# Message sums of a graph layer: three bf16 pieces and two fetched tiles against two float32r pieces and four fetched tiles

**Profile.** One profiled execution on the slowest core, in us unless ns is written; L12 is line 12 of the kernel. 1 busy time (PEld: TensorE's weight loads), 2 busy tenths in 40 slices (PEclk: granted clock), 3 DMA queues, 4 the chain that ended last, 5 costly groups with the idle time before them and its releaser, 6 DMA issues.

```text
span 3562.4 us, 64347 instructions
## 1 busy us (share of the span) xinstructions
PE 3187.2 (89%) x20040; PEld 1823.5 (51%) x20040; DVE 2896.8 (81%) x8886; ACT 999.1 (28%) x1689; POOL 2663.7 (75%) x1764
## 2 busy tenths in 40 slices
PE   4899999999999999999999999976788888899996
PEld 3566666666666666666666666642222222322222
DVE  6688888888888888888888888868677775877886
ACT  3111111111111111111111111133455554233433
POOL 2288888888888888888888888861787888476874
PEclk7999999999999999999999999987899999999998
DMA  8633333333333333333333333315545452232320
GB/s 311 247 49 50 45 44 50 50 50 49 50 44 45 49 50 50 49 50 46 44 49 50 50 49 50 39 2 151 151 127 150 129 151 75 78 89 76 89 64 9
DMA packets 265753, 271.38 MB, mean 76 GB/s; under 512 B 145252, under 2 KB 224717, under 8 KB 265673
## 3 DMA queue, kind: packets, MB, share of 16 engines
q1 hardware_dynamic: 90905, 163.09, 15.3%
q0 software_dynamic: 131712, 19.76, 12.7%
q10 hardware_dynamic: 43056, 87.49, 8.0%
HBM read 189.11 MB, written 81.07 MB: 76 GB/s over the span
## 4 chain that ended last, share of the span: by engine, by line
POOL 47%; PE 19%; issue 17%; DVE 6%; DMA 5%; ACT 3%; SPq 3%; POOLq 1%; DVEq 0%
POOL edge_counts L486 27%; POOL nodes_and_gaps L477 14%; PE PS L1404 6%; PE PS L1427 6%; DMA edge_counts<-small 4%; POOL scores L541 4%; PE PS L1436 3%; SPq L366 2%; POOL counts_and_logs L524 1%; DVE scores L1142 1%; DVE PS L1153 1%; DVE counts_and_logs L1128 1%; PE PS L1416 1%; DMA edge_counts<-counts_and_logs 1%; ACT scores L729 1%
## 5 line engine op out<-in xcount | busy, mean ns | idle before, releaser
L1303 PE MATMUL PS<-scores 128*128 128x320 bf16 x11760 | 1707.2, 303 | 132.5 <-DVE scores L974 69.1
L1303 PEld LDWEIGHTS PS<-scores 128*128 128x128 bf16 x11760 | 1156.9, 99 | 664.4 <-DVE scores L974 160.5
L486 POOL DMA_INDIRECT edge_counts<-small x752 | 1211.6, 1611 | 282.0 <-issue 282.0
L541 POOL TENSOR_TENSOR scores<-scores,max_of_targets 125x896 f32<-125x896 f32 x335 | 701.5, 2140 | 191.4 <-ACT max_of_targets L724 142.0
L477 POOL DMA_INDIRECT nodes_and_gaps<-xj_rows,small x588 | 580.9, 988 | 242.4 <-issue 162.8
L974 DVE TENSOR_SCALAR scores<-scores,small 128x192 bf16<-128x192 bf16 x3136 | 748.2, 304 | 3.5
L889 DVE SCALAR_TENSOR_TENSOR scores<-scores,small,PS 128x512 bf16<-128x512 f32 x784 | 573.0, 731 | 0.0
L1142 DVE TENSOR_TENSOR scores<-PS,counts_and_logs 125x896 f32<-125x896 f32 x350 | 377.8, 1082 | 204.0 <-PE PS L1404 76.9
L624 ACT ACTIVATE scores<-nodes_and_gaps 128x512 bf16<-128x512 f32 x98 | 61.7, 630 | 1403.6 <-DVE nodes_and_gaps L952 929.8
L729 ACT ACTIVATE scores<-scores 125x896 f32<-125x896 f32 x350 | 329.9, 948 | 372.8 <-POOL scores L541 365.9
L1404 PE MATMUL PS<-q_features,k_features 64*125 64x448 f32 x1400 | 371.1, 612 | 68.0 <-DVE scores L1142 65.1
(11 more groups left out here) (192 smaller groups left out, 2124.0 us busy)
## 6 DMA issues: line engine op xcount, KB each, us to landing
counts_and_logs<-edge_counts SPq DMA_DIRECT2D x70, 980.0 KB
scores<-tile_keys ACTq DMA_DIRECT2D x96, 512.0 KB
edge_counts<-counts_and_logs SPq DMA_DIRECT2D x50, 766.0 KB
edge_counts<-counts_and_logs SPq DMA_DIRECT2D x35, 980.0 KB
running_max<-fetch_targets ACTq DMA_DIRECT2D x48, 312.5 KB
max_of_targets<-fetch_targets ACTq DMA_DIRECT2D x48, 312.5 KB
edge_counts<-small POOLq DMA_INDIRECT x752
nodes_and_gaps<-xj_rows,small POOLq DMA_INDIRECT x588
```

The costliest lines, as they stand in the source:

```text
L486: pool.indirect_dma_start(cnt_dram, bass.IndirectOffsetOnAxis(ap=index[:, s:s + 1], axis=0), value[:, s:s + 1], None, compute_op=ALU.add). ...
L541: nc.gpsimd.tensor_tensor(t, t, MB, ALU.subtract).then_inc(sem("shifted"), 1)
L1303: ins = nc.tensor.matmul(PS[:, b, 0:HI * F], onehot[:, s, b * P:b * P + 128], spread[:, s, i].rearrange("p h f -> p (h f)"), start=first a ...
```

**Old kernel.**

- median of 3 runs: 3560.23 us (3559.5 to 3569.17)
- span of the profiled execution: 3562.4 us, mean granted TensorE clock 0.958
- PE busy: 3187.2 us (89%), 20040 matmuls
- DVE busy: 2896.8 us (81%)
- POOL busy: 2663.7 us (75%)
- ACT busy: 999.1 us (28%)

**Task.**

```python
xa = ssp(x)                               # softplus minus log 2
g = f_ij @ W_att.T                        # a filter for each edge, from 16 edge features
x_i = ssp(xa @ W_i.T + b_i)
x_j = ssp(xa @ W_j.T + b_j)
msg = x_j[idx_j] * g                      # idx_j = dst
m = x_i + segment_sum(msg, idx_i)         # idx_i = src
...                                       # three residual blocks, layernorm, two attention layers
```

**Patch.**

- The table rows and the messages are cut into two float32r pieces instead of three bf16 pieces; one-hots and spread pieces are float32r too. To make room the `scores` slots are split into two tensors, and the edge loop's buffers lie under the second.
- Four tiles of eight (2, 3, 6, 7) are fetched by matmuls, four by indirect DMA. Target one-hots are double buffered and made at steps 0, 1, 5 and 6 of VectorE's loop over tiles; the fetches stand ahead of the sums of tiles 0 to 3; VectorE takes them at steps 4 to 7. All fetches use one PSUM bank.
- ScalarE spreads four fifths, VectorE one.
- The filter matmul moves ahead of tile 0, the transposition of edge features one group earlier.

```diff
-FETCHED = (G // 2 - 1, G - 1)
+FETCHED = (2, 3, 6, 7)
+MATCHED_AT = (0, 1, 5, 6)
+FETCHED_AT = (0, 1, 2, 3)
+TAKEN_AT = (4, 5, 6, 7)
+TURNED_AT = 5
-PIECES = 3
-VHI = HI - 1
+PIECES = 2
+BY_VECTOR = (0,)
+BY_SCALAR = (1, 2, 3, 4)
...
-        T = sb("scores", SLOTS * HEADS * D)
+            TOt = below("target_onehots", 2 * 5 * EP)
+            TBt = below("row_table", 5 * PIECES * HI * F)
+            EOt = below("source_onehots", G * LOW)
+            ESt = below("spread_pieces", G * PIECES * HI * F)
+        T2 = sb("late_scores", (SLOTS - EARLY_SLOTS) * HEADS * D)
+        T = sb("scores", EARLY_SLOTS * HEADS * D)
...
 # ScalarE
-            def edge_group(g, last):
+            def edge_group(g, u, late, last):
                 act.wait_ge(sem("messages"), g + 1)
-                nc.scalar.activation(pieces[:, 0, :], msg, ACT.Copy).then_inc(sem("piece1"), 1)
-                act.wait_ge(sem("left1"), g + 1)
-                nc.scalar.activation(pieces[:, 1, :], left, ACT.Copy).then_inc(sem("piece2"), 1)
-                act.wait_ge(sem("piece3"), g + 1)
+                nc.scalar.activation(pieces[:, 0, :].bitcast(f32r), msg, ACT.Copy).then_inc(sem("high_piece"), 1)
+                act.wait_ge(sem("low_piece"), g + 1)
                 for s in range(G):
...
-                    nc.scalar.activation(last_fifth[:, s], pieces[:, :, s * F:(s + 1) * F], ACT.Copy, scale=hi_is[:, VHI, s:s + 1]
-                                         ).then_inc(sem("last_fifth_spread"), 1)
+                    for h in BY_SCALAR:
+                        nc.scalar.activation(spread_pieces[:, s, :, h, :], pieces[:, :, s * F:(s + 1) * F], ACT.Copy, scale=hi_is[:, h, s:s + 1]
+                                             ).then_inc(sem("spread_by_scalar"), 1)
...
 # VectorE
             def match_target(g, f, u, k):
-                dve.wait_ge(sem(f"targets_loaded{u}"), 16 * (k + 1))
-                if not isinstance(g, int) or g:
-                    dve.wait_ge(sem("rows_in_psum"), NF * g)
-                nc.vector.tensor_scalar(target_oh[:, 5 * f:5 * f + 5, :].rearrange("p c e -> p (c e)"),
-                                        target_rows[u][:, f * 5 * EP:(f + 1) * 5 * EP], lane[0:P], None, ALU.is_equal
+                dve.wait_ge(sem(f"targets_loaded{u}"), 16 * NF // 2 * (k + 1))
+                if not isinstance(g, int) or g or f > 1:
+                    dve.wait_ge(sem("rows_in_psum"), NF * g + f - 1)
+                nc.vector.tensor_scalar(target_oh[:, f % 2], target_rows[u][f], lane[0:P], None, ALU.is_equal
                                         ).then_inc(sem("target_matched"), 1)
...
-                nc.vector.tensor_tensor(left, msg, pieces[:, 0, :], ALU.subtract).then_inc(sem("left1"), 1)
+                nc.vector.tensor_tensor(pieces[:, 1, :].bitcast(f32r), msg, pieces[:, 0, :], ALU.subtract).then_inc(sem("low_piece"), 1)
                 for s in range(2, 4):
                     match_low(g, s, first)
-                dve.wait_ge(sem("left1"), g + 1)
-                dve.wait_ge(sem("piece2"), g + 1)
-                nc.vector.tensor_tensor(pieces[:, 2, :], left, pieces[:, 1, :], ALU.subtract).then_inc(sem("piece3"), 1)
-                dve.wait_ge(sem("piece3"), g + 1)
+                dve.wait_ge(sem("low_piece"), g + 1)
                 for s in range(G):
                     if s >= 4:
                         match_low(g, s, first)
+                    taken_here = [f for f in range(NF) if TAKEN_AT[f] == s and not end]
                     for h in range(HI):
-                        if h < VHI:
-                            nc.vector.tensor_scalar(spread[:, s, :, h, :], pieces[:, :, s * F:(s + 1) * F], hi_is[:, h, s:s + 1], None, ALU.mult
-                                                    ).then_inc(sem("tile_spread"), 1)
-                        if s in (4, 7) and not end:
-                            take_fifth(g + 1, s // 5, h, 1 - u)
+                        if h in BY_VECTOR:
+                            nc.vector.tensor_scalar(spread_pieces[:, s, :, h, :], pieces[:, :, s * F:(s + 1) * F], hi_is[:, h, s:s + 1], None, ALU.mult
+                                                    ).then_inc(sem("spread_by_vector"), 1)
+                        for f in taken_here:
+                            take_fifth(g + 1, f, h, 1 - u)
                     if end:
                         continue
                     if s == 0:
                         await_keys(g + 1, 1 - u, k + u)
+                        stage_his(g + 1)
                     match(g + 1, s, 1 - u)
-                    if s in (0, 2):
-                        match_target(g + 1, s // 2, 1 - u, k + u)
-                    if s == 2:
-                        stage_his(g + 1)
+                    for f in range(NF):
+                        if MATCHED_AT[f] == s:
+                            match_target(g + 1, f, 1 - u, k + u)
...
 # TensorE
             def fetch_rows(g, f):
                 pe.wait_ge(sem("target_matched"), NF * g + f + 1)
                 pe.wait_ge(sem("fT_copied"), g + 1)
                 pe.wait_ge(sem("rows_taken"), HI * (NF * g + f))
                 for c in range(5):
                     for i in range(PIECES):
-                        ins = nc.tensor.matmul(rows_out, target_oh[:, 5 * f + c, :], table[c][:, i].rearrange("p h f -> p (h f)"),
+                        ins = nc.tensor.matmul(rows_out, target_oh[:, f % 2, c * EP:(c + 1) * EP], table[:, c, i].rearrange("p h f -> p (h f)"),
                                                start=c == 0 and i == 0, stop=c == 4 and i == PIECES - 1)
                 ins.then_inc(sem("rows_in_psum"), 1)
...
-            def edge_group(g, u, k, first, last):
+            def edge_group(g, u, k, first, late, last):
                 for s in range(G):
+                    if s == 0 and not last:
+                        filters(g + 1)
+                    if s == TURNED_AT and not late and not last:
+                        turn_features(g + 2, u, k + 1)
+                    for f in range(NF):
+                        if FETCHED_AT[f] == s and not last:
+                            fetch_rows(g + 1, f)
                     sum_tile(g, s, first)
-                    if last:
-                        continue
-                    if s == 0:
-                        turn_features(g + 1, 1 - u, k + u)
-                    if s in (1, 3):
-                        fetch_rows(g + 1, s // 2)
-                    if s == 4:
-                        filters(g + 1)
```

More of the change, by code:

```diff
@@ L64 @@
 LOW = LO + 7
-PIECES = 3
-VHI = HI - 1
+PIECES = 2
+BY_VECTOR = (0,)
+BY_SCALAR = (1, 2, 3, 4)
+EARLY_SLOTS = 11
 BEHIND = 4
@@ L79, in build @@
     f32 = mybir.dt.float32
+    f32r = mybir.dt.float32r
     f16 = mybir.dt.float16
@@ L108, in sem, with below @@
             return sems[name]
-        T = sb("scores", SLOTS * HEADS * D)
+        with ExitStack() as overlaid:
+            def below(name, cols, dt=f32r):
+                return overlaid.enter_context(nc.sbuf_tensor(name, [128, cols], dt))
+            TOt = below("target_onehots", 2 * 5 * EP)
+            TBt = below("row_table", 5 * PIECES * HI * F)
+            EOt = below("source_onehots", G * LOW)
+            ESt = below("spread_pieces", G * PIECES * HI * F)
+        assert 2 * 5 * EP + 5 * PIECES * HI * F + G * (LOW + PIECES * HI * F) <= (SLOTS - EARLY_SLOTS) * HEADS * D
+        T2 = sb("late_scores", (SLOTS - EARLY_SLOTS) * HEADS * D)
+        T = sb("scores", EARLY_SLOTS * HEADS * D)
         XH = sb("nodes_and_gaps", QN * D + ON * F)
@@ L144, in build @@
         XA = hTt[:, 0:HC]
-        XJ = T[:, 1200:1200 + HC]
-        XJn = grid(T, NT + 1, 3000, F, P)
+        XJ = T[:, 1160:1160 + HC]
+        XJn = grid(T, NT + 1, 2790, F, P)
         cfill = CL[:, 0:FILL]
-        at = [5000]
+        at = [2790 + (NT + 1) * F + 6]
         def take(n):
@@ L164, in build @@
         f8 = [taken(G * R), taken(G * R)]
-        fT = taken(EP)
-        Wblk = taken(G * F)
+        Wblk = qTt[:, HC + EJ:HC + EJ + G * F]
         low = hTt[:, HC:HC + (2 * ROUND - 1) * EP]
-        low_pairs = taken((2 * ROUND - 1) * EP // 2)
+        low_pairs = CL[:, FILL:FILL + (2 * ROUND - 1) * EP // 2]
         lowh = PS[:, 5, :].bitcast(bf16)[:, 0:(2 * ROUND - 1) * EP]
[L170 to L173, removed]
+        ranked = CL[:, 2000 + G * EP:2000 + G * EP + ROUND * EP].bitcast(bf16).rearrange("p (s c) -> p s c", s=2)
+        fT = CL[:, 2000 + G * EP + ROUND * EP:2000 + G * EP + ROUND * EP + EP]
+        target_oh = TOt[0:P, :].rearrange("p (f c e) -> p f (c e)", f=2, e=EP)
+        o = take(2 * 5 * EP // 2)
+        row_places = [(Rt, 0), (Rt, 320), (MBt, 0), (MBt, 320), (Vt, HC + 2 * NF * NG), (Vt, HC + 2 * NF * NG + 320), (T, o), (T, o + 320)]
+        target_rows = [[t[0:P, a:a + 5 * EP // 2].bitcast(f16) for t, a in row_places[NF * u:NF * u + NF]] for u in range(2)]
```

(92 more changed lines are left out.)

47 lines of the change are left out of this document (21 added, 26 removed).

**Predicted.** The edge loop of 98 groups bounds the kernel, with VectorE becoming its path: 20.5 us of work plus some 3.5 waiting make 24.0 per group, +29 us in all, about 6 back from the tail: 3583 us, predicted 3580, range 3440 to 3740.

**Effect.** Change in run time: +5.6%.

| | before | after |
|---|---|---|
| median | 3560.11 us (4 runs) | 3762.16 us (3759.75 to 3763.13, 4 runs) |
| ratio | | 1.0563, 95% interval 1.0548 to 1.0578 |
| span of the profiled execution | 3562.4 us | 3757.9 us, mean granted clock 0.956 |
| matmuls | 20040 | 17102 |

The change costs 202 us. The span grew by 195.5 us, and nearly all of it lies in the edge loop: from the first to the last of the 98 message products (one per group) it takes 2256.7 us before (69.85 to 2326.57) and 2444.2 us after (81.75 to 2525.97). The loop starts 12 us later, and what follows is 4 us shorter.

The account below looks back on a forecast made before the run.

Parts of the forecast that it names:

- the forecast step: Whole kernel: 98 groups add 29 us, the shorter tail gives back about 6; slower held at 0.53.
- my mechanism: Edge loop: VectorE becomes the path and waits at fetch handoffs of about 1.9 us, together some 3.5 us per group.
- so the 14535 of the window are 95 groups: 23.7 us each: Edge loop before: TensorE instructions in the window, at 153 per group, give 95 groups of 23.7 us.
- My 24.0 us: Edge loop after: predicted group time, VectorE's 20.5 us of work plus some 3.5 us of waiting; 0.3 more than before.
- That makes 20.5 us of work: VectorE per group: 20.3 us busy, spreads -4.6, subtraction -0.6, takes +3.6, wider one-hots +1.8.
- float32r at one pass: TensorE's edge-loop matmuls: one float32r pass takes 0.15 us, so 120 matmuls need about 19 us per group.
- The change takes two gathers from GpSimd (about 21 us left): GpSimd in the edge loop: six gathers lose two, leaving about 21 us per group.
- The other side: Edge loop: earlier fetches cut VectorE's handoff cost to 1.5 us, group 22.0, kernel 3390; faster by over 0.3% held at 0.38.

**Why the prediction was wrong.**

I forecast 3580 us in a range of 3440 to 3740. The measured 3762 us is slower, as I held likelier, but ten times the forecast step and outside the range.

- **Main cause, and my mechanism: right.** VectorE's program order became the path, and it waits in it for the last two of the four fetches, whose target one-hots it makes itself, only one step ahead of the take. The proof is one line: with these two one-hots made one step earlier, and not an operation less, the kernel took 3548 us instead of 3762; VectorE's idle time fell from 3.3 to 0.9 us per group. I had put the waiting at 3.5 us per group and one handoff (from the end of a one-hot to the first take) at 1.9 us; the trace shows 3.1 us before takes (0.25, 0.50, 1.19 and 1.13 us before the four) and 1.9 us.
- **The step that failed first: "so the 14535 of the window are 95 groups: 23.7 us each".** The number of groups was right, but the window of 2250 us ran to 2400 us, past the loop's end at 2347, so I divided some 53 us of other work among them. The groups before took 23.09 us. My 24.0 us after is 0.9 us more than that, not 0.3: this alone hides 0.6 us per group, 60 us of the kernel.
- **The second: "That makes 20.5 us of work" for VectorE.** It was 21.8 us. I started from the busy time of 20.3 us; with the short gaps between operations they took 20.6. Takes of fetched rows came nearly as priced (+3.8 against +3.6). One-hots cost +2.3 instead of +1.8 us: a source one-hot of 632 elements went from 404 to 558 ns, and from its start to the next operation's from 0.34 to 0.47 us, where I had gone from 0.30 to 0.40. Spreads gave 4.3 instead of 4.6 us. Together with small changes elsewhere that is 1.3 us more work; with 0.2 us less idle time than I had (3.3 against 3.5) the group is 1.1 us longer than my 24.0, another 110 us. The edge loop also started 12 us later, which my sum had at nothing.
- **float32r at one pass: right.** Ten matmuls of 320 columns at full clock took 1.62 to 1.74 us, 0.16 to 0.17 each against my 0.15, though their weight loads took 190 instead of 99 ns. TensorE was 80% busy in the loop, down from 95%.
- **"The change takes two gathers from GpSimd (about 21 us left)": the gathers went, the time did not come free.** With only two tiles fetched by matmuls, and float32r pieces and ScalarE's spreads kept, the kernel took 3563 us, no different from before, with VectorE's operations down to 17.8 us: GpSimd's 14 indirect DMAs fill the 23.0 us of a group. With four fetched, their one-hots made earlier and all spreads moved from VectorE to ScalarE, it took 3560 us: GpSimd then waits 2.6 us per group for its count adds to land, and VectorE 1.0 us for gathers. So the edge loop was held by GpSimd near 23 us before, and again in that last run; the changed kernel was slower by what VectorE's 21.8 us of operations and 3.3 us of idle time exceed that.
- **The other side, "the group falls to 22.0 us and the kernel to 3390 us": not reached.** With the two late one-hots made earlier VectorE waited only 0.7 us per group for fetches, but its own operations took 22.0 us and all its idle time 0.9, so the group was 22.9. GpSimd had no free time in that run either, so it is open which of the two would have given way; relieving VectorE as well left the group at 23.0.

That the one-hots' price rose agrees in size with a rule of the Trainium skill, page "VectorE: DVE Perf Modes", section "What auto-detection actually checks": the fastest mode, four elements a cycle, wants operands of 16 bits, and with a 4-byte output two a cycle remain. By that rule, as an estimate, 632 elements take 158 cycles more; the measured rise of 154 ns is of that size, at about one cycle per ns.

**What to carry to other kernels.**

When two engines pass a single buffer to and fro, write down for each handoff what the waiting engine has left to do meanwhile: here two one-hots one step too late cost 214 us, and moving them cost nothing. Count groups by a marker that occurs once in each, not by instructions in a window that may hold other work. Before taking work from an engine, add its gaps and its forced waits to its busy time: GpSimd at 82% busy was full, and the wait for its own adds took the place of the work removed. An engine without free time is not thereby the limit: look also at who waits for it.

**What the runs showed of the hardware.**

- An idle TensorE makes the next matmuls slow, and less work made the kernel slower. With a third of the loop's matmuls left out, TensorE stood idle up to 5.1 us, the mean granted clock over 1000 us fell from 0.98 to 0.80, the ten matmuls of a fetch took 3.58 instead of 1.73 us right after that, and the kernel took 3976 instead of 3762 us. With eight spreads a group moved from VectorE to ScalarE, TensorE idled 2.5 us before the filter matmul and the clock was 0.59 there; the kernel took 3794 us, and 3657 us when ScalarE made TensorE's input first and the clock stayed at 1.00. The Trainium skill, page "TensorE: Matmul & The Clock Gate", section "What's actually happening", says that the throttled state is the default and activity releases it; these runs agree.
- Landing of GpSimd's count adds was slow in one of its two rounds of four per group and not in the other: with four tiles fetched, early one-hots and all spreads on ScalarE, the adds had landed 4.5 us (median) after GpSimd was through with the fourth in one round, and 1.5 us in the other; with two tiles fetched it was 1.5 us in both. The slow round has the loads of keys and targets on the DMA engines beside it, and with two tiles fetched, which halves the loads of targets, these were through before the fourth add. That they are the reason was not tried. ScalarE issues these loads when VectorE has made the matches of a group, so VectorE's pace may enter GpSimd's wait as well.
- With GpSimd without free time and VectorE relieved, VectorE's operations took 21.1 us per group, against 20.3 for the same operations with the one-hots late. The difference lies in the source one-hots, 672 against 581 ns in the mean, three of the eight at 0.82 to 0.85 us; why was not settled.
